# Regrouping the small VectorE operations of a staged two-layer kernel, and moving one weight's sums

**Profile.** How to read it: one execution, slowest core, us unless ns; L and a number is a source line. 1 busy time by engine, 2 the same in 40 slices (tenths; PEclk the granted TensorE clock), 3 DMA queues, 4 the chain that set the end, 5 groups by cost and what they waited for, 6 DMA issues and landing times.

```text
span 2140.8 us, 26407 instructions
## 1 busy us (share of the span) xinstructions
PE 1873.6 (88%) x8968; PEld 840.1 (39%) x8968; DVE 1590.8 (74%) x2341; ACT 1274.8 (60%) x2059; POOL 798.3 (37%) x1152
## 2 busy tenths in 40 slices
PE   0397889977469999999999999999999999999997
PEld 0143434433124444444444444444444444444443
DVE  7699999997467777677777777777777777777761
ACT  3777778765255556556655565656556556655650
POOL 3354555553133333333433333333333333433320
PEclk9999999998679999999999999999999999999998
DMA  9666655676367888888888778787887888788781
GB/s 206 171 172 170 187 138 156 174 205 178 99 137 143 163 166 151 158 165 161 168 156 167 160 157 163 160 171 158 161 165 152 169 164 162 165 161 169 128 157 40
DMA packets 923462, 339.96 MB, mean 159 GB/s; under 512 B 849472, under 2 KB 898624, under 8 KB 923328
## 3 DMA queue, kind: packets, MB, share of 16 engines
q1 hardware_dynamic: 923328, 338.28, 74.3%
HBM read 92.83 MB, written 33.55 MB: 59 GB/s over the span
## 4 chain that ended last, share of the span: by engine, by line
DVE 35%; issue 21%; ACT 19%; POOL 9%; PE 7%; DMA 5%; SPq 3%; POOLq 0%; DVEq 0%; ACTq 0%
ACT slot L785 9%; DVE tiny L1353 8%; DVE tiny L1059 5%; POOL tiny L634 5%; ACT arena L777 5%; POOL tiny L632 4%; DVE slot L1357 3%; ACT tiny L771 3%; DMA slot<-slot 2%; DVE arena L1365 2%; DMA probs<-slot 2%; DVE slot L1340 2%; SPq L316 2%; ACT slot L799 2%; DVE tiny L1107 2%
## 5 line engine op out<-in xcount | busy, mean ns | idle before, releaser
L1357 DVE SCALAR_TENSOR_TENSOR slot<-arena,tiny,slot 128x1024 f16<-128x1024 f32 x256 | 328.3, 1283 | 317.8 <-ACT slot L785 317.7
L955 PE MATMUL sc<-arena,slot 128*128 128x512 f16 x1536 | 376.9, 386 | 34.3 <-ACT arena L777 24.5
L785 ACT ACTIVATE slot<-arena,tiny 128x1024 f16<-128x1024 f32 x256 | 293.7, 1147 | 180.7 <-POOL tiny L634 166.9
L632 POOL TENSOR_SCALAR tiny<-tiny 128x1 f32<-128x1 f32 x256 | 99.3, 388 | 699.6 <-ACT arena L777 699.6
L1353 DVE TENSOR_REDUCE tiny<-sc 128x1 f32<-128x1024 f32 x256 | 306.2, 1205 | 14.3 <-PE sc L955 13.4
L777 ACT ACTIVATE arena<-sc,tiny,head_tab 128x1024 f32<-128x1024 f32 x256 | 308.4, 1205 | 8.5
L771 ACT ACTIVATE tiny<-tiny,head_tab 128x1 f32<-128x1 f32 x256 | 73.9, 289 | 351.0 <-DVE tiny L1353 351.0
L955 PEld LDWEIGHTS sc<-arena,slot 128*128 128x128 f16 x1536 | 151.2, 99 | 223.6 <-ACT arena L777 29.6
L971 PE MATMUL accs<-probs,arena 128*128 128x512 f16 x512 | 194.6, 380 | 13.3 <-issue 13.1
L938 PE MATMUL accs<-wb_hi,slot 128*128 128x512 f16 x512 | 195.1, 381 | 8.5 <-DMA slot<-slot 8.5
L897 PE MATMUL sc<-probs,slot 128*128 128x512 f16 x768 | 177.7, 392 | 28.1 <-DMA slot<-slot 27.1
(11 more groups left out here) (208 smaller groups left out, 2974.4 us busy)
## 6 DMA issues: line engine op xcount, KB each, us to landing
arena<-in_x SPq DMA_DIRECT2D x32, 512.0 KB, 3.6
x_scratch<-arena SPq DMA_DIRECT2D x32, 512.0 KB, 2.9
slot<-x_scratch SPq DMA_DIRECT2D x32, 512.0 KB, 4.0
slot<-in_ctx SPq DMA_DIRECT2D x32, 512.0 KB, 4.3
out<-arena SPq DMA_DIRECT2D x32, 512.0 KB, 3.4
slot<-in_L_ffn_weight SPq DMA_DIRECT2D x12, 512.0 KB, 4.9
slot<-in_L_ffn_Wa SPq DMA_DIRECT2D x12, 512.0 KB, 4.5
slot<-in_L_ffn_Wb SPq DMA_DIRECT2D x12, 512.0 KB, 4.7
```

The costliest lines, as they stand in the source:

```text
L785: act.activation(PH[c % 2], PF[c % 2], ACT.Identity, scale=rinv[c % 2][:]).then_inc(s_ph.sem, 1)
L955: mm = pe.matmul(sc[:, c % 2, h * HALF:(h + 1) * HALF], q[i][:, c * P:(c + 1) * P], k[j][:, h * HALF:(h + 1) * HALF], start=start, stop=stop)
L1357: dve.scalar_tensor_tensor(out=PL[c % 2], in0=PF[c % 2], scalar=rinv[c % 2][:], in1=PH[c % 2], op0=ALU.mult, op1=ALU.subtract).then_inc(s_ ...
```

**Starting point.**

| | before |
|---|---|
| median of three runs | 2144.24 us |
| lowest and highest | 2142.15, 2145.67 us |
| the profiled execution's own time | 2142.6 us |
| its span | 2140.8 us |
| busy share PE, DVE, ACT, POOL | 88%, 74%, 60%, 37% |
| the meeting point (first operation of stage two on VectorE) | 547.57 us |

**Computes.**

```python
def reference(x, ctx_2048, g_xattn, g_ffn, L0_ffn_weight, L0_ffn_norm_weight, L1_ffn_router_w, L1_ffn_Wa, L1_ffn_Wb):
    # _L0_xattn_ref: x in blocks of 1x128 and ctx in blocks of 128x128, each rounded to FP8 by
    # its own largest value, then einsum('emk,enk->emn')
    x = x + jnp.tanh(g_xattn[0]) * _L0_xattn_ref(_layernorm(x, axis=-1), ctx_2048)
    # _L0_ffn_ref: rms_norm, 8 bits by the largest value of the whole tensor,
    # ternary weight by scale = mean(|w|)
    x = x + jnp.tanh(g_ffn[0]) * _L0_ffn_ref(_layernorm(x, axis=-1), L0_ffn_weight, L0_ffn_norm_weight)
    # _L1_xattn_ref: attention of 8 heads with softmax
    x = x + jnp.tanh(g_xattn[1]) * _L1_xattn_ref(_layernorm(x, axis=-1), ctx_2048, ctx_2048)
    # _L1_ffn_ref: two of eight experts of rank 128, chosen by a router
    x = x + jnp.tanh(g_ffn[1]) * _L1_ffn_ref(_layernorm(x, axis=-1), L1_ffn_router_w, L1_ffn_Wa, L1_ffn_Wb)
    return x
```

**Change tried.**

- The small operations on the 8 block factors of an x tile are taken out of the block that followed the maxima at the end of a step. They now stand at the head of the next step (`x_safe`, `x_recip`, `x_factor` and the three parts of `x_split`), between the two context operations.
- VectorE computes variance plus epsilon, which GpSimd did. GpSimd rounds the context tile first in a step; it rounds the x tile at the end, and takes its low part right behind that.
- ScalarE scales tile j+2 where it scaled tile j+3, and the order of its other work in a step changes.
- The sums of absolute values of the feed-forward weight move from ScalarE (steps -8 to -1) to VectorE (steps 13 to 20). Their tiles are loaded into `gamma_b`, into which gamma is loaded again behind them.
- At the meeting point one root of the largest square ratio replaces the roots of all rows.
- At the start, the second group of context tiles is loaded as two groups, and the first two x tiles come ahead of the context's maxima.

```diff
-C_GROUPS = ((0, 4), (4, 4), (8, 3), (11, 1))
+C_GROUPS = ((0, 4), (4, 2), (6, 2), (8, 3), (11, 1))
 C_PAIRS = {12: 2, 13: 0, 14: 2, 15: 0}
-STAT_STEPS = 21
-X_EARLY, NORM_COLS = 2, 4
+STAT_STEPS, SUM_FROM = 21, 13
+X_EARLY = 2
...
         def stats_of(j):
-            return [t for t in range(3 * KB) if j == (t - KB if t < KB else (t - KB) * STAT_STEPS // (2 * KB))]
+            return [t for t in range(2 * KB) if t * STAT_STEPS // (2 * KB) == j]
...
+            def load_sum(t):
+                if t == 0:
+                    sp.wait_ge(gsq.sem, 1)
+                after(sp, s0_red, t - 1)
+                if t < KB:
+                    sp.dma_start(gamma_b[:], weight_tile(0, t)).then_inc(s0_in.sem, 16)
+                else:
+                    sp.dma_start(gamma_b[:], gamma.partition_broadcast(P)).then_inc(gamma_in.sem, 16)
...
+            load_x(2)
+            load_x(3)
             for n in range(X_EARLY):
                 turn_x(n)
-            load_x(2)
...
+                if SUM_FROM - 1 <= j < SUM_FROM + KB:
+                    load_sum(j - SUM_FROM + 1)
...
             def x_rstd(n):
-                i = n % 2
                 pool.wait_ge(x_st.sem, x_st.at(n))
-                after(pool, x_rs, n - 1)
-                pool.tensor_scalar(xa_[:], xmv[:, i, 1:2], LN_EPS, 1.0, ALU.add, ALU.mult).then_inc(x_ra.sem, 1)
-                pool.wait_ge(x_ra.sem, x_ra.at(n))
-                pool.tensor_tensor(xrstd[:, i:i + 1], xa_[:], neg_half[:, 0:1], ALU.pow).then_inc(x_rs.sem, 1)
+                pool.tensor_tensor(xrstd[:, n % 4:n % 4 + 1], xa_[:, n % 2:n % 2 + 1], neg_half[:, 0:1], ALU.pow)\
+                    .then_inc(x_rs.sem, 1)
...
+            def widest_root():
+                pool.wait_ge(g_dve.sem, 4)
+                pool.tensor_tensor(groot[0:1, :], gone[0:1, :], half_pow[0:1, 0:1], ALU.pow).then_inc(g_pool.sem, 1)
...
             for n in range(X_EARLY):
                 x_round(n)
+            for n in range(X_EARLY):
                 x_low(n)
             for j in range(FIRST, LAST + 1):
-                if is_x(j + 2) and j + 2 >= X_EARLY:
-                    x_round(j + 2)
                 if is_c(j + C_ROUND):
                     c_round(j + C_ROUND)
                 if is_x(j + 4) and j + 4 >= X_EARLY:
                     x_rstd(j + 4)
                 if is_x(j + 2) and j + 2 >= X_EARLY:
+                    x_round(j + 2)
                     x_low(j + 2)
...
-                if PREP <= j < PREP + TILES // NORM_COLS - 1:
-                    row_norms((j - PREP) * NORM_COLS, NORM_COLS)
-
-            row_norms(TILES - NORM_COLS, NORM_COLS)
+                if j == TILES - 1:
+                    row_norms(0, 0, TILES - 2)
+
+            row_norms(1, TILES - 2, 2)
+            widest_root()
...
+                if j < 0 and is_c(j + C_ABS):
+                    c_abs(j + C_ABS)
                 if is_x(j + 1) and j + 1 >= X_EARLY:
                     x_high(j + 1)
+                if is_x(j + 2) and j + 2 >= X_EARLY:
+                    x_scale(j + 2)
                 if is_c(j + C_FILL):
                     c_evict(j + C_FILL, 0)
-                if is_c(j + C_ABS):
-                    c_abs(j + C_ABS)
+                if is_x(j + 4) and j + 4 >= X_EARLY:
+                    centre(j + 4)
+                if is_c(j + C_FILL):
+                    c_evict(j + C_FILL, 1)
                 for t in stats_of(j):
                     weight_stat(t)
-                if is_x(j + 3) and j + 3 >= X_EARLY:
-                    x_scale(j + 3)
-                if is_c(j + C_FILL):
-                    c_evict(j + C_FILL, 1)
+                if j >= 0 and is_c(j + C_ABS):
+                    c_abs(j + C_ABS)
+                if PREP <= j < PREP + KB:
+                    weight_high(j - PREP)
                 if is_x(j - 1):
                     x1_square(j - 1)
-                if is_x(j + 4) and j + 4 >= X_EARLY:
-                    centre(j + 4)
-                if PREP <= j < PREP + KB:
-                    weight_high(j - PREP)
...
+                dve.wait_ge(x_st.sem, x_st.at(n, 3))
+                dve.tensor_scalar(xa_[:, i:i + 1], xmv[:, i, 1:2], LN_EPS, 1.0, ALU.add, ALU.mult).then_inc(x_st.sem, 1)
 
             def x_max(n):
-                i = n % 2
                 dve.wait_ge(x_xc.sem, x_xc.at(n))
-                after(dve, x_k, n - 1)
-                after(dve, x_d, n - 2)
+                after(dve, x_am, n - 1, 2)
                 dve.tensor_reduce(xam, blocks(XC[n % 3][:]), AX.X, ALU.max, apply_absolute_value=True)\
                    .then_inc(x_am.sem, 1)
+
+            def x_safe(n):
+                r = n % 4
                 dve.wait_ge(x_am.sem, x_am.at(n, 1))
                 dve.wait_ge(x_rs.sem, x_rs.at(n))
-                dve.tensor_scalar(xsafe[i], xam, xrstd[:, i:i + 1], ACT_EPS, ALU.mult, ALU.max).then_inc(x_am.sem, 1)
+                after(dve, x_d, n - 1)
+                dve.tensor_scalar(xsafe, xam, xrstd[:, r:r + 1], ACT_EPS, ALU.mult, ALU.max).then_inc(x_am.sem, 1)
+
+            def x_recip(n):
+                after(dve, x_k, n - 1)
                 dve.wait_ge(x_am.sem, x_am.at(n, 2))
-                dve.reciprocal(xrec, xsafe[i]).then_inc(x_am.sem, 1)
+                dve.reciprocal(xrec, xsafe).then_inc(x_am.sem, 1)
+
+            def x_factor(n):
+                r = n % 4
                 dve.wait_ge(x_am.sem, x_am.at(n, 3))
-                dve.tensor_scalar(xk[i], xrec, xrstd[:, i:i + 1], FP8_MAX, ALU.mult, ALU.mult).then_inc(x_k.sem, 1)
-
-            def x_factors(n):
-                d, hi, lo = xsafe[n % 2], xdh[:, n % 4], xdl[:, n % 4]
-                after(dve, x_d, n - 1)
-                dve.scalar_tensor_tensor(out=xt2[:], in0=d, scalar=SPLIT7, in1=d, op0=ALU.mult,
-                                         op1=ALU.subtract).then_inc(x_d.sem, 1)
-                dve.wait_ge(x_d.sem, x_d.at(n, 1))
-                dve.scalar_tensor_tensor(out=hi, in0=d, scalar=SPLIT7, in1=xt2[:], op0=ALU.mult,
-                                         op1=ALU.subtract).then_inc(x_d.sem, 1)
-                dve.wait_ge(x_d.sem, x_d.at(n, 2))
-                dve.tensor_tensor(lo, d, hi, ALU.subtract).then_inc(x_d.sem, 1)
+                dve.tensor_scalar(xk[n % 2], xrec, xrstd[:, r:r + 1], FP8_MAX, ALU.mult, ALU.mult).then_inc(x_k.sem, 1)
+
+            def x_split(n, part):
+                d, hi, lo = xsafe, xdh[:, n % 4], xdl[:, n % 4]
+                if part == 0:
+                    dve.scalar_tensor_tensor(out=xt2[:], in0=d, scalar=SPLIT7, in1=d, op0=ALU.mult,
+                                             op1=ALU.subtract).then_inc(x_d.sem, 1)
+                if part == 1:
+                    dve.wait_ge(x_d.sem, x_d.at(n, 1))
+                    dve.scalar_tensor_tensor(out=hi, in0=d, scalar=SPLIT7, in1=xt2[:], op0=ALU.mult,
+                                             op1=ALU.subtract).then_inc(x_d.sem, 1)
+                if part == 2:
+                    dve.wait_ge(x_d.sem, x_d.at(n, 2))
+                    dve.tensor_tensor(lo, d, hi, ALU.subtract).then_inc(x_d.sem, 1)
...
+            def weight_sum(t):
+                dve.wait_ge(s0_in.sem, s0_in.at(t))
+                dve.tensor_reduce(wst[:, t:t + 1], gamma_b[:], AX.X, ALU.add, apply_absolute_value=True)\
+                   .then_inc(s0_red.sem, 1)
...
                 x_max(n)
-            for m in range(PER_BATCH // 2):
-                c_max(m)
+                x_safe(n)
+                x_recip(n)
+                x_factor(n)
+                for part in range(3):
+                    x_split(n, part)
             for n in range(X_EARLY):
-                x_factors(n)
                 x_mask(n)
                 x_step(n)
                 x_add(n)
-            for m in range(PER_BATCH // 2, PER_BATCH):
+            for m in range(PER_BATCH):
                 c_max(m)
             dve.wait_ge(blocked.sem, 1)
             c_widest(0)
...
                 if next_x:
-                    x_factors(j + 2)
+                    x_safe(j + 2)
                 if is_c(j + C_ROUND):
                     c_step(j + C_ROUND)
                 if next_x:
-                    x_mask(j + 2)
+                    x_recip(j + 2)
+                    x_split(j + 2, 0)
+                    x_factor(j + 2)
+                    x_split(j + 2, 1)
                 if is_c(j + C_ROUND):
                     c_add(j + C_ROUND)
                 if next_x:
-                    x_step(j + 2)
-                    x_add(j + 2)
+                    x_split(j + 2, 2)
                 if PREP < j <= PREP + KB:
                     ternary_round(j - PREP - 1)
                     weight_low(j - PREP - 1)
-                if is_x(j + 3) and j + 3 >= X_EARLY:
-                    x_max(j + 3)
                 if is_x(j + 4) and j + 4 >= X_EARLY:
                     x_stats(j + 4)
                 if is_x(j - 2):
                     if j == 2:
                         dve.wait_ge(gsq.sem, 1)
```

(87 more changed lines are left out.)

**After the run.** New time over old: 0.9729, so faster.

The changed kernel takes 2086.49 us (median of four runs, 2083.42 to 2088.82); the kernel before takes 2144.79 us beside it (median of four). The ratio is 0.9729, with a 95% interval of 0.9712 to 0.9746: 58 us are gone.

A forecast was written before the change was run, and what follows sets the result against it. VectorE was taken to bound the first stage, with TensorE's share, about 11.1 us a step, near its floor. Gains of 34 us from the steps and about 5 us from the start gave 2105 us, 8 times in 10 between 2086 and 2124.

The forecast's parts named there:

- VectorE sets the pace, and its holds are what a step can lose: First stage: VectorE, busy 97.12 of 100 us, sets the pace; two held tiny operations lose about 2.3 us a step.
- What is left of the hold: First tiny operation at its new place: 0.3 us still lost with a second reduction between, 1.3 us without one.
- 34 us from the steps: First stage, steps of about 12 us: saves some 1.6 us for 13 steps, 0.8 for 11, 0.5 for eight preparation steps.
- About 5 us from the start: Start: eight weight passes on ScalarE and their loads go, eight more transfers to issue come; about 5 us gained.
- Meeting point and stage two unchanged: After the first stage: the meeting point stays as it is within 1 us, and stage two is untouched.
- The other way, a loop through ScalarE: First-stage steps: nearly full ScalarE delays a loop, giving steps of about 14 us and 2155 us; slower given 0.04.

**Why the prediction was right, and which term was too small.**

The main cause of the gain is that tiny VectorE operations no longer stand beside GpSimd's large ones. Before, two operations on 8 numbers per row took 1.08 and 1.68 us in each step because each ended only when a rounding of 2.1 us on GpSimd did. When only GpSimd's rounding of the context was cut to 64 of 1024 columns, with VectorE's program untouched, the second of them fell to 0.23 us and a step from 13.61 to 12.03 us. In the changed kernel they take 0.67 and 0.23 us, a step takes 11.36 us, and when only the tiny block was moved back beside GpSimd's work a step took 12.94 us and the kernel 2114.4 us instead of 2086.5 us. So runs show 28 of the 58 us for the block's place, and 9 us more for eight sums that moved from ScalarE to VectorE; the rest was read from traces and not isolated.

- **VectorE sets the pace, and its holds are what a step can lose.** Right. A step lost about 2.3 us, and the quickest steps with a context maximum became 2.25 us shorter; the two operations themselves gave 2.0 us of that there. The Trainium skill, in "SBUF — State Buffer", section "Who interferes with whom", says that VectorE and GpSimd share one port pair, and that where a VectorE instruction in a two-port mode meets a GpSimd one, whichever issues first keeps the pair for its whole instruction, and the other blocks. The trace agrees with such a block: the tiny operation ended at 307.81 us, GpSimd's at 307.79 us. In which mode the tiny operation ran, no trace here shows.
- **What is left of the hold.** Right. The forecast was 0.3 us where a second reduction lies between and 1.3 us where none does; above the free 0.23 us it measured 0.4 us (0.64) and 1.4 us (1.64). That the eight moved sums fill just this gap was right as well: with the sums back on ScalarE a step was 11.36 us, as with them on VectorE.
- **34 us from the steps.** Right in sum, 34.8 us, but not in its parts. The forecast was steps of about 12 us; they took 11.36 us where nothing disturbed them. The forecast had no term for what the tiny operations gain by standing between two large ones: moved back in one block, they cost 0.6 us a step beyond their hold. In the 13 steps after the first finished tile this was partly lost again (18.0 us of gain, 20.8 us forecast). Two of them, which make tables, became no shorter, and in three later ones VectorE waited up to 1.03 us for ScalarE, which had waited up to 3.33 us for TensorE. The next 11 steps gave 10.7 us for 8.8 us, and the last seven, those of the preparation, 6.1 us for 4 us.
- **About 5 us from the start.** This term was mis-sized: 20.5 us were measured. Putting the eight sums and their loads back on ScalarE alone made the first tile finish 10.2 us later and the kernel 2095.8 us long, so they alone are worth twice the term. The forecast saw that these passes and their loads go, but netted them against eight more transfers to issue, and did not see that ScalarE waits there for the weight's loads (7.8 us before). Another 4.7 us had been won before the first context constant (its reduction starts at 32.49 us for 37.19 us). In the old trace two operations of the first x tiles take 2.11 and 2.39 us there beside GpSimd's work (0.17 and 0.69 us without it), ahead of the context's maxima; this was read from the traces and not isolated. The remaining 5.6 us were not taken apart. Between 95.86 us and the first finished tile VectorE is full in the old trace and six tiny operations are held, 9.6 us in all for some 1.3 us without it, while in the new one no tiny operation is held there and VectorE waits 4 us for ScalarE instead. That the hold counts at the start too is likely: with only GpSimd's context rounding cut short in the old kernel, the first tile came 9.1 us earlier. The place of the absolute value is not seen among the causes: put back alone, the kernel took 2087.8 us.
- **Meeting point and stage two unchanged.** Right: the meeting point took 7.86 us before and 7.81 us after, and stage two lies within the scatter of six traces.
- **The other way, a loop through ScalarE.** The fear was that x sum, rounding, high part, scaling and mask close a loop which a nearly full ScalarE delays, with steps of about 14 us. It did not come. Steps at 13.46 to 12.82 us look like its beginning, but ScalarE was not full in them: it waited for TensorE, and TensorE for a transposed tile from the DMA queue. The loop that did come is a shorter one, from the x sum through GpSimd's rounding and low part and the held operation back to VectorE; it is 11.36 us long.

So the way was right and the sum too small by the start. The forecast gain was 39 us and the measured one 58 us; at 2086.49 us the time lies half a microsecond inside the lower end of the range (2086 us), and that it did so is luck.

**What to carry to other kernels.**

When a tiny VectorE operation shows a duration of microseconds, look at when it ends: if that is the end of a GpSimd operation, it is held, and its busy time can be had back by placing it where GpSimd is idle. What remains of such a hold can be filled with an operation that is not held, here a reduction, at no cost. And passes on an engine that seems half idle may still cost: eight passes with their loads, taken from ScalarE at the start, brought the first finished tile 10.2 us forward.

**What the runs showed of the hardware.**

Not every VectorE operation was held. From the timeline of the kernel before:

```profile
25.02 2.12 POOL L532 TENSOR_TENSOR slot<-slot,arena 128x1024 f16<-128x1024 f32 x1 [16.34 <-DVE tiny L1120]
25.05 2.11 DVE L1123 SCALAR_TENSOR_TENSOR slot<-tiny 128x8 f32<-128x8 f32 x1
...
209.43 1.90 POOL L525 TENSOR_TENSOR slot<-slot 128x1024 f16<-128x1024 f16 x1
...
209.58 1.28 DVE L1185 SCALAR_TENSOR_TENSOR arena<-sc,tiny,arena 128x1024 f32<-128x1024 f32 x1
...
218.66 0.20 DVE L1113 RECIPROCAL tiny<-tiny 128x8 f32<-128x8 f32 x1
```

A small operation with two inputs in SBUF (line 1123) took 2.11 us beside a rounding of 2.12 us, while a reciprocal of the same size (line 1113) took 0.20 us beside a rounding that ran from 218.56 to 220.68 us, and a large operation with one input in PSUM (line 1185) took 1.28 us with GpSimd's low part beside it. Reductions are not held either: the one that takes a moved sum in the changed kernel took 1.21 us beside the low part (from 306.05 us). The Trainium skill says in the same section of "SBUF — State Buffer" that two SBUF inputs contend with a GpSimd operation that reads SBUF, and that at most one SBUF input outside the two-port modes does not; these rows agree. GpSimd's rounding of an x tile took 2.12 us with VectorE held beside it (at 25.02 us) and 2.14 us with none held (at 303.67 us in the changed kernel), so in these rows it was VectorE that lost.
